# Segment sums of a graph layer on TensorE: even and odd tiles in separate halves of the columns, 264 picked tiles for 255

**Profile.** One profiled execution on the slowest core, in us unless ns is written; L12 is line 12 of the kernel. 1 busy time (PEld: TensorE's weight loads), 2 busy tenths in 40 slices (PEclk: granted clock), 3 DMA queues, 4 the chain that ended last, 5 costly groups with the idle time before them and its releaser, 6 DMA issues.

```text
span 1651.4 us, 50341 instructions
## 1 busy us (share of the span) xinstructions
PE 1602.5 (97%) x18218; PEld 1542.1 (93%) x18218; DVE 1337.4 (81%) x1376; ACT 338.0 (20%) x665; POOL 1231.4 (75%) x1312
## 2 busy tenths in 40 slices
PE   5899999999999999999999999999999999999995
PEld 5899999999999999999999999999999999999992
DVE  5788888788787888888888888878788888888863
ACT  4431111112111211211111111112111121111113
POOL 6777777777777777777777777777777777777773
PEclk9999999999999999999999999999999999999997
DMA  8333332323232333333333233333333333333322
GB/s 175 72 72 73 70 78 66 76 66 77 64 79 66 76 73 71 71 71 73 72 70 78 65 76 71 72 68 73 75 69 72 72 70 72 73 72 71 73 48 44
DMA packets 175754, 120.72 MB, mean 73 GB/s; under 512 B 105013, under 2 KB 153882, under 8 KB 175504
## 3 DMA queue, kind: packets, MB, share of 16 engines
q0 software_dynamic: 41216, 42.27, 14.1%
q1 hardware_dynamic: 105810, 56.86, 13.2%
q10 hardware_dynamic: 28478, 18.34, 4.7%
HBM read 114.14 MB, written 3.20 MB: 71 GB/s over the span
## 4 chain that ended last, share of the span: by engine, by line
POOL 69%; issue 23%; PE 5%; DVE 1%; ACT 1%; ACTq 0%; DMA 0%; POOLq 0%; DVEq 0%
POOL gathered L398 69%; PE p_pick L949 2%; PE p_messages L1000 1%; PE p_messages L956 1%; PE p_messages L932 0%; DVE XZ L698 0%; POOL Y L428 0%; PE p_edges_T L914 0%; PE p_edges_T L882 0%; PE p_messages L871 0%; PE p_messages L937 0%; PE p_pick L846 0%; DVE most L646 0%; ACT block_start L494 0%; DVE least L645 0%
## 5 line engine op out<-in xcount | busy, mean ns | idle before, releaser
L398 POOL DMA_INDIRECT gathered<-Y_rows,src_all x1245 | 1175.2, 944 | 379.6 <-issue 379.3
L949 PE MATMUL p_pick<-Y_parts,onehot_src 128*128 128x192 bf16 x12495 | 1061.9, 246 | 6.8 <-DVE onehot_src L755 5.8
L949 PEld LDWEIGHTS p_pick<-Y_parts,onehot_src 128*128 128x128 bf16 x12495 | 1035.7, 98 | 11.5 <-issue 8.2
L755 DVE TENSOR_TENSOR onehot_src<-p_dve,block_start 128x6272 bf16<-128x6272 int16 x255 | 867.0, 3421 | 6.5
L520 ACT COPY edges_T<-p_edges_T 128x512 f32<-128x512 f32 x196 | 114.6, 585 | 973.8 <-PE p_edges_T L914 969.0
L956 PE MATMUL p_messages<-onehot,messages 128*64 128x72 f32 x3126 | 239.4, 230 | 7.7 <-ACT messages L540 7.7
L956 PEld LDWEIGHTS p_messages<-onehot,messages 128*64 128x64 f32 x3126 | 210.2, 138 | 31.7 <-ACT messages L540 8.5
L932 PE MATMUL p_messages<-w_edges,edges_T 128*128 128x128 f32 x1564 | 213.3, 279 | 3.9 <-ACT edges_T L520 3.9
L739 DVE TENSOR_TENSOR p_messages<-p_messages,gathered 128x512 f32<-128x512 f32 x191 | 133.3, 698 | 93.0 <-DMA gathered<-Y_rows,src_all 73.7
L932 PEld LDWEIGHTS p_messages<-w_edges,edges_T 128*128 128x128 f32 x1564 | 190.9, 192 | 5.3 <-ACT edges_T L520 3.4
L540 ACT ACTIVATE messages<-p_messages 128x512 f32<-128x512 f32 x196 | 117.0, 597 | 299.7 <-DVE p_messages L739 296.5
(11 more groups left out here) (98 smaller groups left out, 179.5 us busy)
## 6 DMA issues: line engine op xcount, KB each, us to landing
row_tile<-Y_rows SPq DMA_DIRECT2D x2560, 0.2 KB
edges<-in_edge_attr_dram SPq DMA_DIRECT2D x190, 192.0 KB
gathered<-Y_rows,src_all POOLq DMA_INDIRECT x1245
edges<-in_edge_attr_dram SPq DMA_DIRECT2D x191, 64.0 KB
src_spread<-in_src_dram ACTq DMA_DIRECT2D x65, 128.0 KB
src_spread<-in_src_dram ACTq DMA_DIRECT2D x125, 64.0 KB
Y_rows<-Y SPq DMA_DIRECT2D x6, 256.0 KB
out_dram<-Y SPq DMA_DIRECT2D x6, 256.0 KB
```

The lines of the kernel that those rows point to most:

```text
L398: nc.gpsimd.indirect_dma_start(out=gathered[c % G][0:parts, j * D:(j + 1) * D], out_offset=None, in_=table, in_offset=bass.IndirectOffsetO ...
L755: nc.vector.tensor_tensor(onehot_src[k % SLOTS][:, :, :], sources.unsqueeze(1).to_broadcast([P, NW, P]), block_start[:, :, :], ALU.is_equa ...
L949: last = nc.tensor.matmul(p_pick[k % 2][:, 0:3 * D], onehot_src[k % SLOTS][:, b, :], Y_parts[:, b, :], start=(b == 0), stop=(b == NW - 1))
```

**Starting point.**

- median of 3 runs: 1653.75 us
- profiled execution: 1653.16 us
- its span: 1651.4 us
- mean granted clock of TensorE: 0.991
- matmul instructions: 18218
- gathers from the table: 1245

**Task.**

```
Y      = relu(concat(x[src], edge_attr) @ M_W.T + M_b)     # one message per edge
Z      = segment_sum(Y, dst)                               # dst is sorted
H_next = relu(concat(x, Z) @ U_W.T + U_b)
out    = layernorm(x + H_next)
```

**Modification.** The eight tiles of a window go by turns into two regions: even tiles into the lower 64 partitions of the bank (and so the lower 64 columns of the array), odd tiles into the upper 64. VectorE adds both regions to `XZ`, the even one where it added the window before, the odd one after the row addition of the next chunk; the count of added chunks comes from the second. The rule for chunks with two picked tiles changes from multiples of 3 and the chunks with remainder 4 by 72 to multiples of 3 and those with remainder 8 by 18; the sum of picks is 264 instead of 255.

```diff
     def picked_tiles(c):
         if not X <= c < NC:
             return []
-        return [TILES - 2, TILES - 1] if c % 3 == 0 or c % 72 == 4 else [TILES - 1]
+        return [TILES - 2, TILES - 1] if c % 9 in (0, 3, 6) or c % 18 == 8 else [TILES - 1]
...
-        p_windows = [p_messages[u][D:P, 0:WIN] for u in range(SLOTS)]
+        p_windows = [[p_messages[u][h0 * D:(h0 + 1) * D, 0:WIN] for h0 in range(2)] for u in range(SLOTS)]
...
-            def add_window(c):
+            def add_even(c, columns):
+                nc.vector.tensor_tensor(columns, columns, p_windows[c % SLOTS][0], ALU.add).then_inc(s_even_added, 1)
+
+            def add_odd(c, columns):
+                return nc.vector.tensor_tensor(columns, columns, p_windows[c % SLOTS][1], ALU.add)
+
+            def window_columns(c):
                 start = dve.value_load(base_i[0:1, c:c + 1], min_val=0, max_val=N - 1)
+                return XZ[D:P, bass.ds(start, WIN)]
+
+            def start_window(c):
+                columns = window_columns(c)
+                if c > 0:
+
+                    dve.wait_ge(s_chunk_added, c)
                 dve.wait_ge(s_window, c + 1)
-                columns = XZ[D:P, bass.ds(start, WIN)]
-                nc.vector.tensor_tensor(columns, columns, p_windows[c % SLOTS], ALU.add).then_inc(s_chunk_added, 1)
+                add_even(c, columns)
+                return columns
+
+            def end_window(c, columns):
+                dve.wait_ge(s_even_added, c + 1)
+                add_odd(c, columns).then_inc(s_chunk_added, 1)
...
                     if narrow:
                         compare(c, base[:, c:c + 1])
                         if c > 0:
-                            add_window(c - 1)
+                            columns = start_window(c - 1)
                     elif c > 0:
                         add_all_windows(c - 1)
                     add_rows(c)
+                    if narrow and c > 0:
+                        end_window(c - 1, columns)
...
                 if narrow:
-                    add_window(NC)
+                    end_window(NC, start_window(NC))
...
                 for j in range(tiles):
-                    last = nc.tensor.matmul(p_windows[u], messages[u][:, j * D:(j + 1) * D],
-                                            onehot[u][:, j, :], start=(j == 0), stop=(j == tiles - 1))
+                    last = nc.tensor.matmul(p_windows[u][j % 2], messages[u][:, j * D:(j + 1) * D],
+                                            onehot[u][:, j, :], start=(j < 2), stop=(j >= tiles - 2))
                 last.then_inc(s_window, 1)
```

More of the change, by code:

```diff
@@ L268, in gnn_residual_layernorm_kernel @@
         s_window_added = sem("s_window_added")
+        s_even_added = sem("s_even_added")
         s_src_spread = [sem(f"s_src_spread{u}") for u in range(SLOTS)]
@@ L769, in add_all_windows @@
                     columns = XZ[D:P, bass.ds(w * WIN, WIN)]
-                    nc.vector.tensor_tensor(columns, columns, p_windows[c % SLOTS],
-                                            ALU.add).then_inc(s_window_added, 1)
+                    add_even(c, columns)
+                    dve.wait_ge(s_even_added, c * NWIN + w + 1)
+                    add_odd(c, columns).then_inc(s_window_added, 1)
                 dve.wait_ge(s_window_added, (c + 1) * NWIN)
```

**Outcome.** Run time went down by 0.55%.

The changed kernel takes 1644.62 us (median of 4 runs, 1643.56 to 1645.78) against 1653.76 us: ratio 0.9945, interval 0.9928 to 0.9962. In a later comparison (e7) it took 1643.37 against 1655.26 us, ratio 0.9935, 0.9922 to 0.9949. It is faster by 9 to 12 us; forecast were 11.6.

The account below looks back on a forecast made before the run. GpSimd's list of gathers was taken to bound the kernel, TensorE nearly as full. Nine fewer gathers (11.25 us) plus 0.3 at the end gave 11.6 us, so 1642.2 us; 8-in-10 range 1639 to 1665.

Parts of the forecast that it names:

- Nine gathers less, 11.25 us: GpSimd's list: nine more picks remove nine gathers of 1.25 us each, 11.25 us straight from the path.
- the tail (0.3 us): Kernel's end: a shorter window before the tail's addition gains at most 0.3 us, since the last transfer is next.
- TensorE's 36.3 us for the picks: TensorE: nine more picks add 36.3 us of work, 1571.2 us in all before the halves' saving.
- no gain from the halves: Rival: window halves save nothing on TensorE and the picks stand alone; slower, about 1674 us, chance 0.18.
- The halves, 0.43 us a window: TensorE's windows: matmuls on different columns overlap, 8 steps instead of 15, saving 0.43 us a chunk (bounds 0 to 0.50).
- Loads in line: Rival: the halves' weight loads still go one after another, saving 0.12 us a window; 1651 to 1660 us, chance 0.17.
- a floor of 61 ns per matmul: Basis of the no-gain rival: line 1011's step suggests a per-matmul minimum independent of columns, so the saving is 0.
- The second addition: VectorE: adding the odd region takes 0.27 us a chunk, at worst 0.70, and stays hidden behind the gathers.
- The eleven chunks lie all along the run, so nothing bunches up: The new rule's eleven chunks with remainder 8 by 18 are spread out, so the extra picks cause no crowding.
- nothing new stands ahead of a pick: TensorE's queue: the moved semaphore and second addition put no new wait before a pick; cost 0.
- The signs named: Expected: 1236 gathers at 1.25 us, windows some 0.7 us, additions under 3 us behind, more VectorE and TensorE waits.
- the signs of being wrong: Windows over 0.95 us, TensorE without waits, additions falling behind, lower clock in many chunks, or gathers over 1.25 us.

Follow-up runs that it names:

- e7: The changed kernel measured once more, unaltered, beside the others on one chip: 1643.37 us, against 1655.26 us for the kernel before.
- e1: The changed kernel with the old rule of picks (255), so the halves alone: 1654.3 us against 1654.47, ratio 0.9996.
- e2: The kernel before with the new rule of picks (264), windows still in one half: 1675.7 us, ratio 1.0127.
- e6: The changed kernel with 275 picks, double chunks never adjacent, and edge loads issued from ScalarE instead of the sync queue: 1629.77 us, ratio 0.9847.
- e9: As e6, with five double chunks more, each beside another: 280 picks, 1220 gathers; 1654.16 us, ratio 0.9998.
- e3: The changed kernel with the same 264 picks but no two double chunks side by side: 1645.99 us, ratio 0.9952.
- e5: Halves with the old 255 picks, each window's four even tiles issued first, then the four odd: 1653.72 us in a single run.
- e8: The changed kernel (264 picks) with the edge loads moved from the sync queue to ScalarE's: 1644.38 us, ratio 0.994.

**Why the prediction was right.**

*What bounds the kernel.* Right, and shown from both sides: without the picks nothing is gained (e1), with TensorE overfull the chain goes over to it (e2), and in e6 and e9 the time follows whichever of the two lists ends later. The busy shares, 97% and 75%, would have named the wrong one.

*Nine gathers less, 11.25 us.* Right. The first gather from the table in the traces of before, of the change and of e7:

```profile
56.72 0.94 POOL L398 DMA_INDIRECT gathered<-Y_rows,src_all  x1 [0.30 <-issue]
```

```profile
57.73 0.94 POOL L400 DMA_INDIRECT gathered<-Y_rows,src_all  x1 [0.30 <-issue]
```

```profile
58.09 0.94 POOL L400 DMA_INDIRECT gathered<-Y_rows,src_all  x1 [0.30 <-issue]
```

In e7, with the step of before, the last gather starts 10.1 us earlier than in before (1603.92 against 1614.04): 11.2 for the nine gathers and 0.3 for the step (1.2487 us against 1.2489), less 1.4 for a list that begins later, and the execution took 1642.95 us, 10.2 less than the profiled one of before. In the first trace the list begins 1.0 us later and its longer step costs 3.0 us, so the last gather is only 7.2 us earlier (1606.84). In the eleven traces the list begins between 56.72 and 58.96 us, latest in e2, whose windows are those of before; the start belongs to the run. The forecast was built on the trace with the earliest, which may be a part of the 1.2 and 2.4 us by which the two medians lie above its 1642.2; against the kernel before in its own comparison e7 gained 11.9 us. On the tail (0.3 us) nothing can be told at this size; that the transfer is what ends it was right.

*TensorE's 36.3 us for the picks.* Right: the rival "no gain from the halves" gave 1674 us, and e2, which is that case, took 1675.7.

*The halves, 0.43 us a window.* Right in kind and somewhat low: 0.49, at the upper bound of 0.50. The choice of 0.43 assumed that the two halves interlock in one queue; they run side by side. Loads in line are refuted by the two loads within 0.14 us. So is a floor of 61 ns per matmul in a window: its loads follow each other by (0.57 - 0.137) / 15 = 29 ns in the mean, where no two matmuls of the kernel before began less than 61 ns apart. What sets the 61 ns of line 1011 stays open; no run here has a longer stream of such short matmuls. The Trainium skill, TensorE: Matmul & The Clock Gate, section "Wait — 56ns, not 53.3ns?", gives some 62 ns per matmul for decoding in one setting; in these bursts of 16 the trace does not agree. Which setting these runs had is not on record.

*VectorE.* Hidden, as forecast, and shown by e1. The second addition took 0.39 us instead of 0.27, within the bounds.

*"The eleven chunks lie all along the run, so nothing bunches up", and "nothing new stands ahead of a pick".* This step failed, without an effect on the time. Each new double chunk (8, 26, 44 and so on) stands just before a multiple of 9, which is a double chunk too, and VectorE works through both comparisons of the second before it sums the picks of the first. The timeline of VectorE and TensorE at such a place:

```profile
233.64 6.76 DVE L757 TENSOR_TENSOR onehot_src<-p_dve,block_start 128x6272 bf16<-128x6272 int16 x2
...
240.31 0.61 DVE L721 TENSOR_REDUCE gathered<-p_pick 128x64 f32<-128x192 f32 x2
```

```profile
240.72 4.55 PE L971 MATMUL p_pick<-Y_parts,onehot_src 128*128 128x192 bf16 x33 [2.33 <-DVE gathered L721]
```

TensorE has two places for a pick's result. Neither was free until VectorE came to the sums at 240.31, and TensorE stood still for 2.33 us. It had the time, because GpSimd's list is longer; e3 takes the pairs away and is no faster, and e9 shows what such waits may cost where there is no time to spare.

*The signs named.* The gathers, the window and TensorE's waits for comparisons (23.0 us against 5.8) came as forecast. Two signs did not come. VectorE's row additions wait less for gathers, not more, before and in the change (us in total, times, longest):

```profile
DVE p_messages L739 <- DMA gathered<-Y_rows,src_all: 73.7, 50, 4.5
```

```profile
DVE p_messages L741 <- DMA gathered<-Y_rows,src_all: 17.9, 18, 2.4
```

And the additions do not stay under 3 us behind the last gather from chunk 35 on: in 74 of the 160 chunks they are further behind, up to 8.0 us, mostly after the pairs (before it was 58, up to 6.9). The last pair, the last gather and the addition of chunk 189:

```profile
1561.79 0.94 POOL L400 DMA_INDIRECT gathered<-Y_rows,src_all  x1 [0.30 <-issue]
...
1570.22 0.70 DVE L741 TENSOR_TENSOR p_messages<-p_messages,gathered 128x512 f32<-128x512 f32 x1
```

These 7.5 us are down to 1.5 by chunk 194. That the last pair stands far enough from the end for this was not worked out beforehand and is luck. Of the signs of being wrong, the lower clock did come, in nine pauses, but in too few of the 190 chunks to matter, and the gathers over 1.25 us belonged to one run, as e7 shows.

**What to carry to other kernels.**

Where an engine runs through a list of equal instructions with only "issue" between them, the time is the list's length times its step, and the other engines are budgets: work can be moved off the list as long as the fullest of the others still ends before it. With the windows in halves 255 and 264 picks gave 1654 and 1644 us; with the edge loads on ScalarE's queue as well, 275 gave 1630 and 280 gave 1654. After each move look for the next budget that is used up, also among the queues that show no busy time: at 275 picks it was the sync queue with its row and edge loads.

**What had not been expected of the hardware.**

Two column ranges of TensorE's array work fully side by side, loads included, each with its own step of 62 ns; with all matmuls of one range issued first, the other range is reached only some three matmuls ahead (e5).

In the first trace of the changed kernel TensorE's granted clock falls to half, that is from 2.4 to 1.2 GHz, nine times in mid-run (six times in e7), and never in the trace of before. Two stretches at the wait shown above (columns: stretch, us, busy time and instructions of PE, PEld, DVE, ACT and POOL in turn, granted clock, DMA share, GB/s):

```profile
238.00:241.70 3.70, 1.37 (x16) 1.14 (x15) 3.67 (x5) 0.59 (x1) 2.80 (x3) 0.99 0.14 29
241.70:245.10 3.40, 3.40 (x24) 3.23 (x22) 3.27 (x5) 0.89 (x2) 2.78 (x3) 0.50 0.25 52
```

TensorE was busy for 1.37 of 3.70 us, and in the next 3.40 us it ran at half the clock. Here a TensorE that is faster than its suppliers thus gave a part of the gain back in clock. In mid-run that lay beside the gathers and cost nothing that the runs show; after the last gather it is on the path (e8).
